# Layer 1's adjacency products in pieces between the gathers of a graph kernel

### What does this kernel compute?

```python
msgs = z[edge_dst] @ Wd + z[edge_src] @ Ws + edge_weight[:, None] * ww[None, :] + bm
agg = segment_max(msgs, edge_dst)               # 0 where a node has no edge
hidden = relu(z @ W1a + agg @ W1b + b1)
x1 = layernorm(x + hidden @ W2 + b2)            # with z = x

def sage(x, Wl, bl, Wr):
    mean = segment_sum(x[src], dst) / maximum(deg, 1)
    return mean @ Wl.T + bl + x @ Wr.T

h = relu(sage(x1, W1l, b1l, W1r))               # "layer 1": 128 -> 256
out = layernorm(x1 + sage(h, W2l, b2l, W2r))    # "layer 2": 256 -> 128
```

### What was edited?

Of each of the blocks 0 to 4 of layer 1's columns, the products with tiles 0 to 21 are now made while the gathers run: 25 pieces of four tiles, each over two groups, and 5 pieces of two tiles at the last groups, 330 matmuls of 512 columns in all. A piece's parts are loaded back from DRAM into a buffer of four tiles (`quad`), it is summed in one PSUM bank (`L_BANK`), and VectorE adds it to sums in SBUF, which lie over the used part of `aggT`. In groups with such work there are no spare matmuls. Blocks 5 and 6 are multiplied with tiles 0 to 21 in the drain. What is left of each block, tiles 22 to 24 (9 matmuls), comes at its turn, and VectorE adds the sums before it multiplies with the scale. The blocks' order is 5, 0, 1, 2, 3, 4, 6. To make room, the ring of one-hots goes from 5 superbatches to 4, that of the weight rows from 3 groups to 2, and the bank of `products` from two to one; VectorE's scan comes ahead of the one-hots; the bias of layer 2, until now a matmul of one row per tile, is added by VectorE to the `x1` rows.

```diff
-HR = 5
+HR = 4
 GR = 3
 MR = 3
+WR = 2
...
+LATE = NT - 3
+ORDER = (5, 0, 1, 2, 3, 4, 6)
...
+def plan():
+    made = []
+    for p in range(5):
+        s = 32 * p + 38
+        for q in range(p):
+            made.append((s, p, 4 * q, 4 * q + 4, True))
+            s += 3
+        s = max(s, 32 * p + 49)
+        for j in range(p + 1):
+            made.append((s, j, 4 * p, 4 * p + 4, j == 0))
+            s += 2
+    for j in range(5):
+        made.append((NG - 3 + j, j, 20, LATE, j == 0))
+    return made
+
+
+PIECES = plan()
+DRAIN = ((NG + 4, 5, 0, 8), (NG + 7, 5, 8, 16), (NG + 9, 5, 16, LATE), (NG + 11, 6, 0, LATE))
...
+        T_BANK, S_BANK, L_BANK, A_BANK, M0, M1 = bank[0:2], bank[2], bank[3], bank[4:6], bank[6], bank[7]
...
+                    if g >= WR:
+                        sp.wait_ge(t_ps, g - WR + 1)
+                    sp.dma_start(wp9[:, g % WR, 0:n], wp_d[:, 512 * g:512 * g + n]).then_inc(l_wp[g % WR], 16)
...
+                def load_quad(c, h0, h1, stored):
+                    sp.wait_ge(piece_ps, c)
+                    sp.wait_ge(x1_st, 32 * stored)
+                    sp.dma_start(quad[:, 0:h1 - h0, :], tiled(parts_d, h0, h1 - h0)).then_inc(l_quad, 16)
...
+                    for c, _, _, h0, h1, load in pieces(k):
+                        if load:
+                            load_quad(c, h0, h1, len([t for t in range(NT) if turn(t) + 13 <= k]))
...
+                for i, (a, b) in enumerate(((0, 8), (8, 16), (16, 20))):
+                    sp.dma_start(gparts[:, a:b, :], tiled(parts_d, a, b - a)).then_inc(l_parts[i], 16)
+                sp.dma_start(late[:, 0:NT - 22, :], tiled(parts_d, 20, NT - 22)).then_inc(l_parts[2], 16)
...
+                def add_piece(c, j, first):
+                    n = width(j)
+                    acc, made_by = aggT[:, 512 * j:512 * j + n], (L_BANK if c < len(PIECES) else bank[j - 5])
+                    dve.wait_ge(piece_ps, c + 1)
+                    if c:
+                        dve.wait_ge(acc_sb, c)
+                    if first:
+                        nc.vector.tensor_copy(acc, made_by[:, 0:n]).then_inc(acc_sb, 1)
+                    else:
+                        nc.vector.tensor_tensor(acc, made_by[:, 0:n], acc, ALU.add).then_inc(acc_sb, 1)
...
                 for k in range(SLOTS):
                     if k < NG:
+                        scan(k)
+                    for c, s, j, h0, h1, _ in pieces(k, 1) + pieces(k):
+                        if s + (h1 - h0) // 2 - 1 == k:
+                            add_piece(c, j, h0 == 0)
+                    if k < NG:
                         one_hots(k)
                         pick(k)
-                        scan(k)
                     for t in tiles(k, 9):
...
+                    if k == NG + 10:
+                        add_piece(len(PIECES), 5, True)
+                    if k == NG + 12:
+                        add_piece(len(PIECES) + 1, 6, True)
...
+                    dve.wait_ge(acc_sb, len(PIECES) + 2)
+                    link(nc.vector.tensor_tensor(meanT[:, 0:n], bank[i % 3][:, 0:n], aggT[:, 512 * j:512 * j + n], ALU.add))
+                    nc.vector.tensor_tensor(meanT[:, 0:n], meanT[:, 0:n], scT[:, 0:n], ALU.mult).then_inc(mean_sb, 1)
...
+                    link(nc.vector.tensor_tensor(a, a, b2b[0:k, :].unsqueeze(1).broadcast_to([k, m, F]), ALU.add))
...
+                    if pieces(g) or any(h1 - h0 == 4 for _, _, _, h0, h1, _ in pieces(g, 1)):
+                        return 0
...
-                        last = nc.tensor.transpose(S_BANK[g % 2][:, b * P:(b + 1) * P], S[:, g % 2, b * P:(b + 1) * P], ident[:, :])
+                        last = nc.tensor.transpose(S_BANK[:, b * P:(b + 1) * P], S[:, g % 2, b * P:(b + 1) * P], ident[:, :])
...
-                def layer1(j, h0, h1):
-                    n = width(j)
-                    if h0 == 0 and j >= 3:
-                        pe.wait_ge(mean_sb, j - 2)
+                def products_of(o, j, h, row, start, stop):
+                    k, n = size(h), width(j)
+                    for i in range(3):
+                        last = nc.tensor.matmul(o[:, 0:n], row[0:k, i * F:(i + 1) * F], adj[0:k, h, 512 * j:512 * j + n],
+                                                start=start and i == 0, stop=stop and i == 2)
+                    return last
+
+                def half_piece(c, j, h0, h1, at, load):
+                    if at == h0:
+                        pe.wait_ge(l_quad, 16 * len([p for p in PIECES[:c + 1] if p[4]]))
+                        pe.wait_ge(ae_sb, supers(last_group(4 * j + 3))[-1] + 1)
+                        if c:
+                            pe.wait_ge(acc_sb, c)
+                    for h in (at, at + 1):
+                        last = products_of(L_BANK, j, h, quad[:, h - h0, :], h == h0, h == h1 - 1)
+                    if at + 2 == h1:
+                        last.then_inc(piece_ps, 1)
...
+                def drain_piece(j, h0, h1):
                     for h in range(h0, h1):
-                        k = size(h)
-                        for i in range(3):
-                            last = nc.tensor.matmul(bank[j % 3][:, 0:n], parts[0:k, h, i * F:(i + 1) * F], adj[0:k, h, 512 * j:512 * j + n],
-                                                    start=h == 0 and i == 0, stop=h == NT - 1 and i == 2)
-                    if h1 == NT:
-                        last.then_inc(l1_ps, 1)
+                        last = products_of(bank[j - 5], j, h, part(h), h == 0, h == LATE - 1)
+                    if h1 == LATE:
+                        last.then_inc(piece_ps, 1)
 
                 for k in range(SLOTS):
                     if slots(k, 1) is not None:
                         products(k - 1)
+                    for c, _, j, h0, h1, load in pieces(k, 1):
+                        if h1 - h0 == 4:
+                            half_piece(c, j, h0, h1, h0 + 2, load)
+                    for c, _, j, h0, h1, load in pieces(k):
+                        half_piece(c, j, h0, h1, h0, load)
                     if k < NG:
                         rows_T(k)
                     if slots(k, 1) is not None:
...
                         values(t)
                     for t in tiles(k, 2):
                         degrees(t)
-                    if k == NG + 4:
-                        pe.wait_ge(l_parts[0], 16)
-                        layer1(0, 0, 8)
-                    if k == NG + 7:
-                        pe.wait_ge(l_parts[1], 16)
-                        layer1(0, 8, 16)
-                    if k == NG + 9:
-                        pe.wait_ge(l_parts[2], 16)
-                        layer1(0, 16, NT - 2)
-                    if k == NG + 11:
-                        layer1(1, 0, 12)
-                    if k == NG + 13:
-                        layer1(1, 12, NT - 2)
+                    for i, (at, j, h0, h1) in enumerate(DRAIN):
+                        if at == k:
+                            if i == 0:
+                                pe.wait_ge(ae_sb, NS)
+                            if i < 3:
+                                pe.wait_ge(l_parts[i], 32 if i == 2 else 16)
+                            drain_piece(j, h0, h1)
+
+                def layer1(i):
+                    if i >= 3:
+                        pe.wait_ge(mean_sb, i - 2)
+                    for h in range(LATE, NT):
+                        last = products_of(bank[i % 3], ORDER[i], h, part(h), h == LATE, h == NT - 1)
+                    last.then_inc(l1_ps, 1)
+
                 pe.wait_ge(parts_sb, NT)
-                layer1(0, NT - 2, NT)
-                layer1(1, NT - 2, NT)
-
-                def hidden(j):
-                    n = width(j)
+                pe.wait_ge(acc_sb, len(PIECES) + 2)
+                layer1(0)
+                layer1(1)
...
-                            nc.tensor.matmul(o, hB[:, a, c:c + k], w2lr[:, a, :], start=a == 0, stop=False)
-                        last = nc.tensor.matmul(o, one_r[0:1, 0:k], b2_lr[0:1, :], start=False, stop=True)
+                            last = nc.tensor.matmul(o, hB[:, a, c:c + k], w2lr[:, a, :], start=a == 0, stop=a == 1)
...
-                        layer1(j + 2, 0, NT)
+                        layer1(j + 2)
```

More of the change, by code:

```diff
@@ L141, in gnn_kernel @@
         area = sb("area", [P, AREA])
-        (src_n, lo_n, key_n, key3_n, key2_n, gring, hot_l, hot_d, hot_x, S, St, mask, edge, sel, i_key, i_lo, i_hi, i_rel,
-         aggT, xr, xTt, hasB, tmp, hT, pt, zr, scB) = carve(
+        (aggT, xr, xTt, hasB, tmp, hT, pt, zr, scB, edge,
+         src_n, lo_n, key_n, key3_n, key2_n, gring, hot_l, hot_d, hot_x, S, St, mask, sel, i_key, i_hi, i_rel, quad) = carve(
             area,
+            (f32, AW), (f32, F), (f32, P), (f32, P), (f32, P), (f32, P), (bf16, 3, F), (f32, 2, P), (f32, P), (bf16, WR, 512),
             (i32, 2, NS), (f32, 2, NS), (f32, 2, NS), (bf16, 2, 2 * NG), (bf16, NS + 1),
@@ L147, in gnn_kernel, with part @@
```

(125 more changed lines are left out.)

11 lines of the change are left out of this document (2 added, 9 removed).

### Where does the old version spend its time?

The page is one execution under the profiler, slowest core; times in us unless marked ns, Lnnn a source line. Parts: engine busy times, 40 slices in busy tenths (PEclk is TensorE's granted clock), DMA queues, the critical chain, the costliest instruction groups (busy, mean ns, idle before and its releaser), DMA issues.

```text
span 1356.1 us, 25105 instructions
## 1 busy us (share of the span) xinstructions
PE 1203.1 (89%) x8190; PEld 848.9 (63%) x8190; DVE 810.3 (60%) x3016; ACT 374.7 (28%) x1182; POOL 748.4 (55%) x789
## 2 busy tenths in 40 slices
PE   5588889998998998898999899899998999968998
PEld 4366666776776676666776677677766444534554
DVE  6367757876676876577867568776757101122443
ACT  2133323332332333233333233333333000111000
POOL 0577777777777777777777777777773000000000
PEclk9799988988898998898999789998979999976999
DMA  5433333433333333333333333333333211121110
GB/s 145 120 87 85 87 86 91 91 91 84 90 88 93 88 94 89 83 90 93 91 91 94 81 89 94 94 87 91 91 81 86 82 41 39 40 70 35 31 32 25
DMA packets 108396, 109.84 MB, mean 81 GB/s; under 512 B 23042, under 2 KB 93445, under 8 KB 108261
## 3 DMA queue, kind: packets, MB, share of 16 engines
q1 hardware_dynamic: 81176, 55.66, 15.5%
q0 software_dynamic: 25024, 51.30, 15.3%
q10 hardware_dynamic: 2061, 1.20, 0.3%
HBM read 94.20 MB, written 13.88 MB: 80 GB/s over the span
## 4 chain that ended last, share of the span: by engine, by line
PE 51%; POOL 23%; issue 12%; DVE 6%; DMA 4%; ACT 2%; SPq 1%; ACTq 0%; DVEq 0%
POOL area L707 23%; PE bank L1352 8%; PE bank L1271 8%; PE bank L1189 6%; PE bank L1216 4%; PE bank L1193 4%; PE bank L1203 4%; PE bank L1219 3%; PE bank L1233 3%; DMA area<-zs_d,area 2%; PE bank L1330 2%; PE bank L1190 2%; DVE area L874 2%; PE bank L1261 1%; PE bank L1331 1%
## 5 line engine op out<-in xcount | busy, mean ns | idle before, releaser
L707 POOL DMA_INDIRECT area<-zs_d,area x782 | 747.3, 956 | 283.5 <-issue 231.0
L874 DVE TENSOR_TENSOR_SCAN area<-area,bank 128x512 f32<-128x512 bf16 x196 | 249.6, 1273 | 278.8 <-PE bank L1193 277.9
L582 ACT CAST adj_w<-bank 128x325 f32 x391 | 175.8, 450 | 474.8 <-PE bank L1222 469.6
L855 DVE TENSOR_SCALAR area<-area 128x325 bf16<-128x325 f16 x782 | 246.3, 315 | 0.0
L1216 PE MATMUL bank<-area 128*128 128x13 f32 x1564 | 223.8, 255 | 0.5 <-ACT area L590 0.5
L1189 PE MATMUL bank<-area 128*128 128x325 f16 x1173 | 209.4, 318 | 13.2 <-DMA area<-wp_d 13.2
L1216 PEld LDWEIGHTS bank<-area 128*128 128x128 f32 x1564 | 213.4, 198 | 9.7 <-ACT area L590 0.7
L854 DVE TENSOR_SCALAR area<-area 128x128 bf16<-128x128 bf16 x782 | 214.8, 275 | 6.3 <-issue 4.1
L1219 PE MATMUL bank<-area 128*128 128x325 bf16 x782 | 178.0, 309 | 0.0
L590 ACT COPY area<-bank 128x512 f32<-128x512 f32 x196 | 114.5, 584 | 196.4 <-PE bank L1203 194.4
L1193 PE MATMUL bank<-ident,area 128*128 128x128 f32 x782 | 133.2, 294 | 27.2 <-DMA area<-zs_d,area 27.0
(11 more groups left out here) (152 smaller groups left out, 1028.2 us busy)
## 6 DMA issues: line engine op xcount, KB each, us to landing
area<-mask_d SPq DMA_DIRECT2D x195, 128.0 KB, 3.2
area<-zs_d,area POOLq DMA_INDIRECT x782
area<-wp_d SPq DMA_DIRECT2D x195, 9.0 KB
zr_d<-area SPq DMA_DIRECT2D x24, 128.0 KB
area<-zr_d SPq DMA_DIRECT2D x6, 512.0 KB, 3.6
parts_d<-area SPq DMA_DIRECT2D x23, 96.0 KB
wp_d<-adj_w SPq DMA_DIRECT2D x9, 192.0 KB
adj_w<-in_x_dram SPq DMA_DIRECT2D x3, 512.0 KB, 6.2
```

What stands on the lines that cost most here:

```text
L582: nc.scalar.copy(adj[:, :, bass.ds(at, W)], A_BANK[s % 2][:, 0:COLS].rearrange("p (h w) -> p h w", w=W))
L707: pool.indirect_dma_start(gring[:, g % GR * 4 + s % 2 * 2 + u, :], None, zs_d[0:N, :], bass.IndirectOffsetOnAxis(ap=src_n[:, u, s:s + 1], ...
L855: nc.vector.tensor_scalar(hot_d[:, r, u, :], i_key[:, 0:COLS], key_n[:, u, s:s + 1], None, ALU.is_equal)
L874: nc.vector.tensor_tensor_scan(S[:, g % 2, 0:n], mask[:, g % MR, 0:n], T_BANK[g % 2][:, 0:n], S[:, (g + 1) % 2, 511:512] if g else 0.0, AL ...
```

### What were the times without the change?

| | before |
|---|---|
| median of 3 runs | 1407.21 us (1383.18 to 1410.2) |
| the profiled execution, its time | 1358.21 us |
| the profiled execution, its span | 1356.1 us |
| TensorE busy, mean granted clock | 1203.1 us (89%), 0.913 |
| VectorE / ScalarE / GpSimd busy | 810.3 (60%) / 374.7 (28%) / 748.4 us (55%) |

### Faster or slower?

New time over old: 0.9542, so faster.

| | before | after |
|---|---|---|
| median (lowest to highest), 10 runs each | 1380.84 us (1356.14 to 1410.2) | 1302.45 us (1299.1 to 1321.8) |
| the profiled execution's span | 1356.1 us | 1293.3 us |
| TensorE busy / mean granted clock | 1203.1 us / 0.913 | 1127.6 us / 0.931 |
| VectorE busy | 810.3 us | 846.2 us |

The ratio is 0.9542 (95% interval 0.9507 to 0.9578). It leaves out runs in which a lower clock was granted for long, and so is nearer to the ratio of the two spans, 0.954, than to that of the medians.

A forecast was written before the change was run, and what follows sets the result against it. GpSimd was taken to pace the gathers, and TensorE to carry the chain after them. About 48 us saved less 5 lost is 43, off 1407: 1364 us; predicted 1366, between 1335 and 1398.

The forecast's parts named there:

- 43 us less, off 1407: Whole kernel: about 48 us saved less 5 us lost is 43 us, off 1407, giving 1364 us.
- the six steps from block to block: Blocks after the first W1l product: six steps of 16 to 17 us, with layer 2 beginning near 1193 instead of 1242 us.
- the base of 1407 us: Whole kernel: the time before the change, from which the forecast took its 43 us saving.
- GpSimd sets the pace of the gathers, and TensorE has little to spare: Gathers: 782 indirect DMAs take about 978 us, 5.0 us a group; TensorE is busy 275 of 300 us.
- 5 us lost in the gathers: Gathers: TensorE gains 20 us of work, VectorE 30 additions; the ring of three groups absorbs most, leaving 5 us lost.
- 25 us saved in the drain: Drain: three blocks' worth no longer fill TensorE; first W1l product near 1082 instead of 1107 us, 25 us saved.
- Bias matmuls go, VectorE gets two more steps, and six steps of 16 to 17 us follow: Blocks: from an uncovered step of 17.2 us, with bias matmuls gone and two VectorE steps added, 16 to 17 us each.
- The way to the other side, TensorE passing 5.0 us by 0.6 us in each of 55 groups with pieces: Gathers: that overrun, plus 20 us from a halved clock in the tail, leaves 1395 us, within 2%; within 2% given 0.27.

### Why was the prediction wrong in its size?

The direction and the main mechanism were right: the kernel got faster because layer 1's products now run while GpSimd gathers. The forecast was 43 us less, off 1407; between the two profiled executions it is 62.8, and the median came to 1302.45. Two terms of the sum were mis-sized: the six steps from block to block, put at 16 to 17 us each, some 99 in all, took 76.5, and the base of 1407 us was 49 above the execution that the forecast's rows were read from (1358.2).

The main cause of the gain, by experiment: with everything but the bias changed, the kernel took 1312.4 us of span against 1356.1, 43.7 less, and moving the bias row from TensorE to VectorE on top of that took 19.1 more off (1293.3); alone on the kernel before, the bias is worth some 21 us by its stages. The 43.7 us are 25.6 in the drain and 27.9 in the blocks, less 9.1 given back in the gathers and 0.7 in the rest. That they come so near the forecast 43 is luck: the forecast has the bias gone, and here it is still on TensorE. The smaller rings and the new order of VectorE, tried alone on the kernel before, gave none of it (ratio 1.0115, 0.996 to 1.027).

Point by point:

- **GpSimd sets the pace of the gathers, and TensorE has little to spare: right, with a condition.** GpSimd issued its 782 gathers in the same busy time (747.3 and 745.8 us). But the pieces took the room of the spare matmuls: with the spares put back into the groups with pieces, one run at a clock no lower than the changed kernel's took 1319.7 us, some 18 more, and three at lower clocks 1346 to 1353; in the profile of one of those GpSimd waited 74.5 us for TensorE in place of 19.3.
- **5 us lost in the gathers: too low.** The last group ended 11.1 us later. The last gather was issued only 2.4 us later (1032.1 to 1034.5 us); the other 8.7 us lie behind it, where the five late pieces run, of 1.46 us at full clock and 2.77 at half, and where a stretch at a low clock fell. With the bias put back the loss was 9.1 us, but 6.3 of it came before the last gather and 2.7 behind it; so the loss repeats, and where it falls doesn't. The changed kernel's windows:

```profile
1000.00:1013.00 13.00, 10.81 (x97) 8.46 (x96) 8.29 (x32) 3.44 (x13) 9.81 (x11) 0.99 0.37 90
1013.00:1040.00 27.00, 26.57 (x129) 17.89 (x128) 15.30 (x58) 7.12 (x22) 14.37 (x16) 0.63 0.29 76
1040.00:1056.00 16.00, 14.75 (x120) 10.45 (x118) 11.62 (x41) 4.99 (x17) 0.00 (x0) 1.00 0.04 12
```

- **25 us saved in the drain: right**, 25.6. The first `W1l` product came at 1092.9 us, not 1082, for the gathers' 11 us.
- **Bias matmuls go, VectorE gets two more steps, and six steps of 16 to 17 us follow: this is the step that failed.** It took the kernel before's uncovered step from one block to the next, 17.2 us, which has the bias matmuls in it, and took off only about 0.7 us for the bias's going and VectorE's additions together. With the bias put back on TensorE, the five steps after the first were 16.9 us on average, as the forecast has them without it; without it they were 14.4. So the bias's going is worth 2.5 us a step. It lies on the path: only when a block's products with `W2l` and `W2r` and the bias rows behind them are done may VectorE overwrite the relu's tile. VectorE's new steps mostly don't lie on it. One block of the changed kernel, all engines:

```profile
1110.44 3.75 PE L1403 MATMUL bank<-area 128*128 128x512 f32 x4 [5.34 <-issue]
...
1113.99 4.22 PE L1415 MATMUL bank<-area 128*128 128x256 f32 x16
...
1118.41 1.29 DVE L1019 TENSOR_TENSOR area<-bank,area 128x512 f32<-128x512 f32 x2 [8.07 <-PE bank L1415]
1119.62 0.42 DVE L1029 TENSOR_TENSOR area<-area 128x256 f32<-128x256 f32 x1
...
1119.73 1.06 ACT L669 ACTIVATE area<-area 128x1024 f32<-128x1024 f32 x1 [11.18 <-DVE area L1019]
...
1121.14 0.42 DVE L1033 TENSOR_TENSOR area<-bank,area 128x256 f32<-128x256 f32 x1 [1.11 <-issue]
...
1124.07 0.68 DVE L1008 TENSOR_TENSOR area<-bank,area 128x512 f32<-128x512 f32 x1
...
1124.79 0.69 DVE L1009 TENSOR_TENSOR area<-area 128x512 f32<-128x512 f32 x1
...
1125.58 3.57 PE L1403 MATMUL bank<-area 128*128 128x512 f32 x4 [5.33 <-issue]
```

  The path goes `W1l` products (L1403), `W2` products (L1415), VectorE's join (L1019), relu (L669), the split of two pairs, the mean (L1008, now with L1009). The first bias addition (L1029) runs under the relu and costs nothing, the second 0.4 us; L1009 adds 0.7. Against that a tile's bias row cost 0.62 us, four times a block.
- **Six steps of that size: also wrong.** The first, 1092.9 to 1097.6, is 4.7 us, since no pairs stand between the first two `W1l` products. First to last it was 76.5 us. Against six steps of 16.5 us, 11.8 us of the difference are the first step and 10.7 the other five, chiefly for the bias; the way from the last `W1l` product to layer 2, by the forecast's figures 12 us, took 14.4. The gain from the first `W1l` product to layer 2's main run (1107.3 to 1241.7, now 1092.9 to 1183.9) is 43.4 us, where 23 were forecast. Another 5 us came in layer 2, whose first 24 matmuls now run before the last pair is split.
- **43 us less, off 1407: the base failed too, and it weighs most in the time.** The 43 us were worked out from an execution of 1358.2 us and taken off a median of three runs; over ten runs that median was 1380.84. Off 1358.2 the same 43 us give 1315, and the changed kernel's profiled execution took 1295.1. Of the 61.6 us between the sum, 1364, and the median measured, the base makes 49.0 and the saving 19.8; 7.3 go back, as the changed kernel's median lies above its profiled time too. The kernel before lost more to a low granted clock than the changed one (22.6 us between profiled time and median), which makes the medians differ by 78 us; no run here shows why.
- **The way to the other side, TensorE passing 5.0 us by 0.6 us in each of 55 groups with pieces: not seen.** The last gather came 2.4 us later, where it had 33. Its sum doesn't come out either: 33 and 20 on 1364 is 1417, not 1395.

The sum of the saving: 43 forecast, less 6.1 in the gathers, plus 0.6 in the drain, 20.4 in the blocks and 5.0 in layer 2, is the measured 62.8 but for rounding.

The Trainium skill bears on the bias: "TensorE: Matmul & The Clock Gate" (section "Why this matters for your kernels") says that a single matmul with a contraction of 32 takes the same time as one with 128. The trace of the kernel before agrees for a contraction of one: the bias rows (L1331) took 480 ns on average, the products of 128 partitions beside them (L1330) 465.

```profile
L1330 PE MATMUL bank<-area 128*128 128x256 f32 (+1 forms) x100 | 33.4, 465 | 0.9 <-ACT area L627 0.9
L1331 PE MATMUL bank<-area,one_r 1*128 1x256 f32 (+1 forms) x50 | 19.8, 480 | 0.0
```

### What carries over to other kernels?

A matmul of one row that adds a bias cost as much here as one of 128 rows, so on a chain that TensorE bounds it is a dear addition (some 20 us for 25 tiles); price it apart from what an idle engine does in its stead, and ask of each whether it lies on the path. When work moves out of a stage, take the step that is left from the trace, and then take out of it what else the change removes, and take the first step by itself. Take a saving off the time of the execution it was read from, not off a median of other runs. Work may move under a stage that another engine paces if what filled TensorE there goes at the same time. And a smaller ring can make the order of an engine's instructions decisive: with VectorE's scan put back behind the one-hots, the changed kernel, whose ring of one-hots has four places in place of five, took 455 us more.

### What did the runs show of the hardware?

- **Fewer matmuls were not faster.** With 275 of the 330 moved matmuls left out, the clock granted between 100 and 1000 us was 0.88 in place of 0.95, and the gathers ended 8 us later. Clock and load are seen together here; that the one made the other isn't shown.
- **The clock falls while TensorE is busy, too.** Between 1013 and 1040 us of the changed kernel it was 0.63, a mix of the levels of 1.2 and 2.4 GHz, with TensorE busy for 26.6 of 27 us; in the 13 us before it was busy for 10.8.
- **A pause costs the matmuls behind it.** In the changed kernel the four instructions of a block's `W1l` product took 1.98 us where matmuls led up to them, and 3.57 to 3.75 us after 5 to 7 us of waiting; the granted clock was 1.00 between 1092.9 and 1094.8 us, and 0.50 between 1110.4 and 1114.0, the level of 1.2 GHz. The Trainium skill's "TensorE: Matmul & The Clock Gate" (section "HAM oscillation — how this bites in real kernels") says of a kernel whose bursts of matmuls are parted by waits for DMA that each wait puts the engine back to its slow clock, in which the next burst starts. This trace agrees, with those numbers, though its waits are for VectorE.
- **With the bias rows the clock stayed low in the last block.** After the last `W1l` product, which follows a wait of about 6 us in each kernel, it was 0.50 for all of the 17.3 us to layer 2 in the three profiled kernels with the bias on TensorE (the kernel before, alone or with the smaller rings, and the changed one with the bias put back), and a tile's products with `W2l` and `W2r` took 2.0 us in place of 1.06. In the five with the bias on VectorE it rose on the way (0.58 to 0.76 over the 7.8 us from there), and layer 2 began after 8 to 9 us. Why it rose in the one and not in the other isn't shown.
